# Two-layer graph kernel on one core: left scores through memory, a third adjacency buffer, degrees from layer 1, last pair by tile

### Which function is being tuned?

```python
deg = maximum((adj != 0).sum(-1), 1)
h = relu(layernorm(x))                      # layer 1
attn_a, attn_b = sigmoid(concat[adj @ h, h] @ Wa.T + ba), the same with Wb, bb
hs = h @ W_sa; s_left = hs @ a_sa[:256]; s_right = hs @ a_sa[256:]
e = where(adj != 0, exp(-leaky_relu(s_left[:, None] + s_right[None, :], 0.01)), 0)
x = x + sigmoid(attn_a * ((e / (e.sum(1) + 1e-5)) @ hs) + attn_b * (adj @ (h @ W_gcnb) + b_gcnb))
h = relu(layernorm(x))                      # layer 2
a_norm = rsqrt(deg) * (adj + eye) * rsqrt(deg)      # deg is a column on both sides: (adj + eye) / deg
x = x + relu((a_norm @ h + h) @ W + b)
```

### What does the change do?

The left scores of pair 0 are still spread with a matmul; those of pairs 1 to 6 and 7 to 12 are written from `srw` to HBM and read back with a partition stride of zero into `slw`, in two groups. x and weights are split over both queues with x first, `turn(1)` and `project(0)` come behind `dense(0)`, and the filler matmuls (`keep_busy`) are dealt out anew. `stage` serves as a third buffer of the adjacency in layer 2. The degree column is taken from `neighbours` of layer 1, its reciprocals are made once, and the self term carries the weight `(1/deg + 1) * wmax`. The last pair of layer 2 is multiplied, finished and stored tile by tile.

```diff
+    SPREAD = [(1, 7), (7, PAIRS)]
+        adj1 = [adjT[1][:], adjT[0][:], stage[:]....rearrange("p (u e i v) -> p u e i v", u=PAIRS, e=2, v=2)]
 # sync
-            for k, w in enumerate((W_sa, W_g)):
-                sp.dma_start(wsg[k], ...)
-            load_x(sp, 0, (2, 3))
+            load_x(sp, 0, (0, 1))
+            sp.dma_start(wsg[0], W_sa...)          # scalar's queue: load_x(act, 0, (2, 3)), then W_g
+            def spread_left(g):
+                a, b = SPREAD[g]
+                sp.wait_ge(srw_ok, b)
+                sp.dma_start(bass.AP(sl_store.tensor, 2 * P * a, [[1, P], [P, 2 * (b - a)]]), srw[:, 2 * a:2 * b, 3],
+                             allow_slow_non_contiguous=True).then_inc(sl_out[g], 16)
+                sp.wait_ge(sl_out[g], 16)
+                sp.dma_start(slw[:, a:b], bass.AP(sl_store.tensor, 2 * P * a, [[0, P], [2 * P, b - a], [1, 2 * P]])
+                             ).then_inc(sl_in[g], 16)
+            spread_left(0); keep_adj(0); spread_left(1); keep_adj(1) ... keep_adj(10)
+            sp.wait_ge(tr_ok, NC * PAIRS)
             for k in range(2, PAIRS):
                 for c, (u0, u1) in enumerate(CHUNKS):
-                    sp.wait_ge(part_done[c], k - 1)
-                    dst = adjT[(k + 1) % 2][:, u0:u1]...
+                    if k >= 3:
+                        sp.wait_ge(part_done[c], k - 2)
+                    dst = adj1[k % 3][:, u0:u1]...
 # gpsimd, score_parts
-                for e in range(2):
-                    ins = pool.tensor_scalar(diag[:, e], ident[:], srw[:, 2 * i + e, 3:4], None, ALU.mult)
 # scalar
-                if s < PAIRS:
-                    left(s)
+                if s == 0:
+                    left_first()
+                act.activation(degs[:, 2 * m:2 * m + 2], accA[m % 2][:]...[:, :, 0], ACT.Copy)    # in gated_b
 # tensor
-                        dst = bank(accA[m % 2], e)[:, 0:D + 2]
-                        pe.matmul(dst, w, HI[:, t, G0:HIW], start=(t == 0), stop=False)
-                        ins = pe.matmul(dst, w, LO[:, t, D:LOW], start=False, stop=(t == TILES - 1))
+                        dst = bank(accA[m % 2], e)
+                        pe.matmul(dst[:, 0:D + 4], w, HI[:, t, ONE:HIW], start=(t == 0), stop=False)
+                        ins = pe.matmul(dst[:, 2:D + 4], w, LO[:, t, D:LOW], start=False, stop=(t == TILES - 1))
-            keep_busy(10)
+            keep_busy(8)
             spread_weights(0, 3, 1)
-            keep_busy(10)
+            keep_busy(4)
             turn(0)
-            keep_busy(6)
-            turn(1)
-            project(0)
+            keep_busy(16)
             for s in range(PAIRS):
                 dense(s)
-                if s < 2:
+                if s == 0:
+                    project(0)
+                    turn(1)
                     keep_busy(4)
-                widen(s)
+                    widen_first()
                 if s + 2 < PAIRS:
                     turn(s + 2)
+                if s < 4:
+                    keep_busy(6)
 # tensor, layer 2: dst has D columns, not D + 1; weights from adj1[k % 3]; the order before the third pair
-            pooled(0, LAST - 2); pooled(1, LAST - 2); turn1(LAST); pooled(0, LAST - 1); pooled(1, LAST - 1)
-            dense1(LAST); pooled(2, 0..5); pooled(0, LAST); pooled(1, LAST); pooled(2, 6..12)
+            pooled(2, 0..1); turn1(LAST); pooled(2, 2..4); dense1(LAST); pooled(2, 5..7)
+            pooled(0, 10..12); pooled(1, 10..12); pooled(2, 8..12)
-            for k in range(3, PAIRS):
+            for k in range(3, LAST):
                 for u in range(PAIRS):
                     pooled(k, u)
+            for e in range(2):
+                pooled_tile(LAST, e)
 # vector, output
-                    dve.tensor_scalar(degm[:, e:e + 1], bank(acc, e)[:, D:D + 1], 1.0, None, ALU.max)
-                dve.tensor_tensor(wm[:], acc[:]..., hp, ALU.add)
-                dve.reciprocal(drp[:], degm[:])
-                dve.tensor_scalar(drw[:], drp[:], wmax[:, 3:4], None, ALU.mult)
+            def pooled_out(k, e):
+                dve.scalar_tensor_tensor(out=[wx, wm][k % 2][:, e], in0=bank([accA[1], accA[0], accE][k % 3], e)[:, 0:D],
+                                         scalar=drw[:, t:t + 1], in1=hpw[:, e], op0=ALU.mult, op1=ALU.add)
```

More of the change, by code:

```diff
@@ L102, in gnn_kernel @@
         w1l = sb("w1l", [P, HALVES, D], F16)
-        degm = sb("degm", [P, 2])
-        drp = sb("drp", [P, 2])
-        drw = sb("drw", [P, 2])
+        degs = sb("degs", [P, TILES])
+        degm = sb("degm", [P, TILES])
+        drp = sb("drp", [P, TILES])
+        drw = sb("drw", [P, TILES])
+        selfw = sb("selfw", [P, TILES])
         tcol = sb("tcol", [P, 2, 2])
@@ L175, in gnn_kernel @@
         wide = sem("wide")
-        sl_ok = sem("sl_ok")
+        left_ok = sem("left_ok")
+        sl_out = [sem(f"sl_out{g}") for g in range(len(SPREAD))]
+        sl_in = [sem(f"sl_in{g}") for g in range(len(SPREAD))]
         el_ok = sem("el_ok")
@@ L218, in gnn_kernel @@
         hi1_ok = sem("hi1_ok")
-        one1_ok = sem("one1_ok")
         lo1_ok = sem("lo1_ok")
-        adj_ld = [[sem(f"adj_ld{c}_{b}") for b in range(2)] for c in range(NC)]
+        adj_ld = [[sem(f"adj_ld{c}_{b}") for b in range(3)] for c in range(NC)]
         part_done = [sem(f"part_done{c}") for c in range(NC)]
@@ L227, in gnn_kernel @@
         tcol_ok = sem("tcol_ok")
-        deg_c = sem("deg_c")
+        degm_ok = sem("degm_ok")
         drp_ok = sem("drp_ok")
         drw_ok = sem("drw_ok")
-        pt_c = sem("pt_c")
+        selfw_ok = sem("selfw_ok")
+        tile_done = sem("tile_done")
         y_ok = sem("y_ok")
@@ L260, in out_count @@
         def out_count(k, b):
-            return 16 * sum(3 if ORDER[j] == LAST else 1 for j in range(k + 1) if j % 2 == b)
+            return 16 * sum({LAST: 3, LAST - 2: 2}.get(ORDER[j], 1) for j in range(k + 1) if j % 2 == b)
         block = ctx.enter_context(nc.Block())
@@ L279, in _ @@
             sp.dma_start(b1rep[:], bass.AP(b1.tensor, 0, [[0, P], [1, D]])).then_inc(rep_in, 16)
[L281 to L284, removed]
+            spread_left(0)
+            keep_adj(0)
+            spread_left(1)
+            for m in range(1, LAST - 1):
+                keep_adj(m)
             for b in range(2):
                 sp.wait_ge(stored[b], 16 * len(range(b, LAST - 1, 2)))
+            sp.wait_ge(tr_ok, NC * PAIRS)
             for k in range(2, PAIRS):
                 for c, (u0, u1) in enumerate(CHUNKS):
-                    sp.wait_ge(part_done[c], k - 1)
-                    dst = adjT[(k + 1) % 2][:, u0:u1].rearrange("p u e i v -> p (u e i v)").bitcast(U32)
-                    sp.dma_start(dst, adjT_store[ORDER[k], :, 256 * u0:256 * u1]).then_inc(adj_ld[c][k % 2], 16)
+                    if k >= 3:
+                        sp.wait_ge(part_done[c], k - 2)
+                    dst = adj1[k % 3][:, u0:u1].rearrange("p u e i v -> p (u e i v)").bitcast(U32)
+                    sp.dma_start(dst, adjT_store[ORDER[k], :, 256 * u0:256 * u1]).then_inc(adj_ld[c][k % 3], 16)
         @block.gpsimd
@@ L469, in first_halves, with left_first @@
                     act.activation(dst, src[:, e], ACT.Copy).then_inc(hi_ok, 1)
-            def left(i):
-                act.wait_ge(wide, i + 1)
-                act.activation(slw[:, i], pw[:, 256:512], ACT.Copy).then_inc(sl_ok, 1)
+            def left_first():
+                act.wait_ge(wide, 1)
+                act.activation(slw[:, 0], pw[:, 256:512], ACT.Copy).then_inc(left_ok, 1)
             def leaky(m, u):
@@ L477, in leaky @@
                 if n == 0:
-                    act.wait_ge(sl_ok, 1)
+                    act.wait_ge(left_ok, 1)
+                if u == 0 and m in [a for a, _ in SPREAD]:
+                    act.wait_ge(sl_in[[a for a, _ in SPREAD].index(m)], 16)
                 if m == 0:
@@ L538, in _ @@
             first_weights(1)
+            norm(1)
             for s in range(PAIRS + 5):
@@ L587, in store_out @@
                 m = ORDER[k]
+                if k == LAST:
+                    for e in range(2):
+                        act.wait_ge(o_ok, k + 1 + e)
+                        dst = bass.AP(out.tensor, (m * 64 + e) * D, [[QN * D, 4], [2 * D, QUAD], [1, D]])
+                        act.dma_start(dst, osb[k % 2][:, e]).then_inc(o_out[k % 2], 16)
+                    return
                 act.wait_ge(o_ok, k + 1)
@@ L634, in project @@
                 if i >= 1:
-                    pe.wait_ge(sl_ok, i)
+                    pe.wait_ge(srw_ok, i)
+                if i == 1:
+                    pe.wait_ge(left_ok, 1)
                 for e in range(2):
@@ L751, in pooled, with pooled_tile @@
                     for e in range(2):
[L752 to L755, removed]
+                        w = adj1[k % 3][:, u, e, :, v]
+                        dst = bank(SETS[k % 3], e)[:, 0:D]
+                        pe.matmul(dst, w, HI1[:, t, :], start=(t == 0), stop=False)
```

(111 more changed lines are left out.)

61 lines of the change are left out of this document (32 added, 29 removed).

### What did one profiled run look like?

How to read it: one execution, slowest core, us unless ns; L and a number is a source line. 1 busy time by engine, 2 the same in 40 slices (tenths; PEclk the granted TensorE clock), 3 DMA queues, 4 the chain that set the end, 5 groups by cost and what they waited for, 6 DMA issues and landing times.

```text
span 647.1 us, 13487 instructions
## 1 busy us (share of the span) xinstructions
PE 617.8 (95%) x5333; PEld 528.0 (82%) x5333; DVE 438.2 (68%) x869; ACT 365.3 (56%) x877; POOL 271.5 (42%) x378
## 2 busy tenths in 40 slices
PE   6777999999999999999999999999999799999994
PEld 3445677888888888888888888888888688888883
DVE  4577665799999898989898988988752323122131
ACT  2566676779888787878787777879632000000000
POOL 3547463355435162435353366313134253425331
PEclk9798999999999999999999999999999999999998
DMA  8904572397364554656563644000010365555521
GB/s 201 194 4 131 81 170 44 50 195 180 51 164 89 124 142 74 156 80 160 73 164 53 164 50 58 2 1 2 1 51 2 115 244 172 171 161 178 183 76 32
DMA packets 38549, 68.62 MB, mean 106 GB/s; under 512 B 3159, under 2 KB 30809, under 8 KB 37079
## 3 DMA queue, kind: packets, MB, share of 16 engines
q0 software_dynamic: 28544, 22.15, 23.6%
q1 hardware_dynamic: 7906, 41.68, 19.8%
q10 hardware_dynamic: 2037, 3.94, 2.3%
HBM read 67.74 MB, written 22.15 MB: 139 GB/s over the span
## 4 chain that ended last, share of the span: by engine, by line
PE 87%; POOL 4%; DVE 3%; issue 2%; DMA 1%; ACT 1%; ACTq 0%; POOLq 0%; DVEq 0%
PE accE L703 11%; PE accE L705 11%; PE accA L682 11%; PE accE L704 11%; PE accA L683 11%; PE accA L755 8%; PE accA L754 8%; PE accE L754 4%; PE accE L755 4%; POOL diag L337 1%; PE tp L610 1%; POOL stage L317 1%; PE pw L726 1%; PE pw L727 1%; PE pw L728 1%
## 5 line engine op out<-in xcount | busy, mean ns | idle before, releaser
L703 PE MATMUL accE<-HI,Z 128*128 128x257 f16 x676 | 184.3, 273 | 0.0
L705 PE MATMUL accE<-HI,E 128*128 128x257 f16 x676 | 184.1, 272 | 0.0
L704 PE MATMUL accE<-LO,Z 128*128 128x256 f16 x676 | 183.9, 272 | 0.0
L485 ACT ACTIVATE Z<-LO,sr 128x256 f32<-128x256 f32 x338 | 151.3, 497 | 40.0 <-PE accE L705 40.0
L682 PE MATMUL accA<-HI,adjT 128*128 128x258 f16 x676 | 154.1, 273 | 0.0
L683 PE MATMUL accA<-LO,adjT 128*128 128x258 f16 x676 | 154.0, 273 | 0.0
L494 ACT ACTIVATE Z<-Z,sr 128x256 f32<-128x256 f32 x338 | 150.2, 497 | 0.1
L945 DVE TENSOR_TENSOR E<-Z 128x512 bf16<-128x512 f32 x169 | 140.7, 832 | 5.8
L939 DVE TENSOR_TENSOR Z<-adjT,Z 128x512 f32<-128x512 bf16 x169 | 120.3, 712 | 18.8 <-ACT Z L494 18.6
L755 PE MATMUL accA<-LO,adjT 128*128 128x256 f16 x468 | 103.5, 273 | 0.0
L754 PE MATMUL accA<-HI,adjT 128*128 128x257 f16 x468 | 103.5, 273 | 0.0
(11 more groups left out here) (116 smaller groups left out, 761.6 us busy)
## 6 DMA issues: line engine op xcount, KB each, us to landing
adjT_store<-adjT SPq DMA_DIRECT2D x11, 1664.0 KB, 6.7
adjT<-adjT_store SPq DMA_DIRECT2D x11, 896.0 KB, 4.7
stage<-in_adj_dram POOLq DMA_DIRECT2D x48, 192.0 KB, 5.0
adjT<-adjT_store SPq DMA_DIRECT2D x11, 768.0 KB, 6.3
stage<-in_adj_dram POOLq DMA_DIRECT2D x36, 224.0 KB, 8.1
out_dram<-late ACTq DMA_DIRECT2D x12, 256.0 KB
stage<-in_adj_dram POOLq DMA_DIRECT2D x12, 223.5 KB, 9.7
xs<-in_x_dram SPq DMA_DIRECT2D x5, 256.0 KB, 6.0
```

What stands on the lines that cost most here:

```text
L485: ins = act.activation(Z[:, n % RING, v], slw[:, m], ACT.Relu, bias=sr99[:, t:t + 1], scale=1.0 - SLOPE)
L703: pe.matmul(dst[:, 0:D + 1], zhi, HI[:, t, 0:D + 1], start=(t == 0), stop=False)
L704: pe.matmul(dst[:, 0:D], zhi, LO[:, t, 0:D], start=False, stop=False)
L705: ins = pe.matmul(dst[:, 0:D + 1], zlo, HI[:, t, 0:D + 1], start=False, stop=(t == TILES - 1))
```

### What were the times without the change?

| what | value |
|---|---|
| median of three runs | 654.1 us |
| the profiled execution's own time | 648.95 us |
| its span | 647.1 us, mean granted clock 0.986 |
| PE busy, whole span | 617.8 us (95%) |
| 19.30 to 65.00 us: PE, DVE, ACT, POOL busy | 37.03, 30.63, 27.25, 29.39 us of 45.70 us |
| 65.00 to 101.00 us: PE, ACT busy | 35.67, 24.41 us of 36.00 us |
| 101.00 to 480.00 us: PE busy, matmuls | 379.00 us, 3439 |
| 500.00 to 530.00 us: PE busy, matmuls, granted clock | 26.14 us, 227, 0.94 |
| 530.00 to 638.50 us: PE busy, matmuls, granted clock | 108.04 us, 986, 1.00 |
| 638.50 to 647.10 us: PE busy, DVE busy | 0.00, 2.27 us |

### What was predicted before the run?

The prediction took TensorE to bound the kernel, busy without a gap from 101 to 480 us. Head 7, reload 5 and tail 2 less 0.3 us for columns, about 14 us, take 654.1 to 640 us, range 632 to 647 us.

### Did it help?

Change in run time: -3.2%.

The changed kernel takes 634.07 us, the median of four runs (630.86 to 634.77); the kernel before takes 652.75 us (650.88 to 656.37). The ratio is 0.968, with a 95% interval of 0.963 to 0.973. The profiled execution took 634.38 us, its span is 632.5 us with a mean granted clock of 0.991.

The account below looks back on a forecast made before the run.

Parts of the forecast that it names:

- the three places: Head, reload in layer 2 and tail: gains of 7, 5 and 2 us forecast.
- The forecast sum of 14 us: Whole kernel: 7 + 5 + 2 - 0.3, about 14 us, the 0.3 us lost to changed matmul columns.
- The reload, 5 us: Layer 2, third pair's adjacency: a third buffer removes the 3.9 us wait and 1.1 us of lower clock.
- The tail, 2 us: Behind the last matmul: two half-size VectorE operations leave about 0.9 us of 2.8 us; 2 us taken.
- The 1.9 us of VectorE: Tail: 2.8 us from last matmul to VectorE's end shrink to about 0.9 us with two half-size operations.
- the transfer and the end behind it stay: Tail, after VectorE's last operation: the last store and the kernel's end take as long as before.
- The head, 7 us: Head: gain from dropping the left scores' matmul broadcast and its waits, including a little from the earlier first `dense`.
- the matmuls and waits of the spread at 15.1 us: Head, upper bound: twelve matmuls, 6.5 us, plus TensorE's waits of 7.1 us for `diag` and 1.5 us for ScalarE's copy.
- the ring: Before 65 us: TensorE, ScalarE and VectorE, each busy 60 to 80%; other waits expected to take up about half.
- its sentence on the other side: Head: ring or arrivals set the steps, scattered score stores delay adjacency transfers; 657 us; slower given 0.03.
- The start of the first `dense`, "a little": Head: the first `dense` starts earlier and gives a little, counted within the 7 us.
- the fillers: Head: 24 new filler matmuls of 0.11 us each, 2.6 us, expected to fall partly on the path.

### Why was the prediction right and where it was wrong?

The prediction named the three places and the direction, faster by about 14 us to 640 us with a range of 632 to 647 us; measured are 634.07 us against 652.75 us, 18.7 us less. The main cause of the gain is that TensorE's waits and its extra matmuls went from the path in three places, and runs that take one piece back price them: the third adjacency buffer 5.9 us (with two buffers again the kernel took 639.97 us), the left scores through memory 4.1 us (with the matmul spread again 638.16 us), the last pair by tile 3.4 us (whole again it cost 627.75 against 624.37 us, on a base without the gap told of below). Those are 13.4 of the 18.7 us. What kept the gain from being larger is one new gap of TensorE: the small scattered store of the scores held up an adjacency load, and that cost 9.7 us (624.37 us with the same scores stored in whole lines).

The forecast sum of 14 us and the 14.6 us between the two profiled executions agree by luck: the head gave 4.2 us where 7 was forecast, the reload 5.9 us where it was 5, and the tail 4.3 us where it was 2.

**The reload, 5 us: right, in place and mechanism.** It was put together of the wait of 3.9 us and 1.1 us of lower clock. With two buffers again the wait came back at 3.9 us and the time rose by 5.9 us, 5.7 us in the trace.

**The tail, 2 us: one step failed.** The 1.9 us of VectorE came as forecast, 2.8 to 1.0 us: in the trace about 1.2 us of them are the degree chain and the addition of the self term that are made earlier now (2.8 to 1.6 us with the last pair whole), the rest the halved operations. The step that failed is "the transfer and the end behind it stay". Only one tile of the last pair is left to store behind the last matmul, 128 KB instead of 256 KB, and from VectorE's end to the end of the span are 3.7 us instead of 6.2 us. With the last pair whole again they are 6.3 us. Nothing runs beside the last transfer, so its length is on the path; its 128 packets are 1 KB instead of 2 KB long, and whether the bytes or the packets' length set the time was not separated. The tail gave 4.3 us by the two traces.

**The head, 7 us: 4.2 us in the traces, the sum of two mistakes that partly offset each other.** The prediction bounded the matmuls and waits of the spread at 15.1 us and took about half, since other waits would take up the rest. They did not. With the scores stored in whole lines (a run that leaves out their right order), the spread through memory was worth 13.8 us (638.16 to 624.37 us) against the spread by matmul. Part of that is a term that the prediction did not have: from 19.3 to 65 us the granted clock was 0.93 with the matmul spread and 1.00 without it, some 3 us by an estimate from these two figures. The other 10 us or so are matmuls and waits, two thirds of the bound and not half. TensorE's waits for `diag` were 6.5 us with the matmul spread, and no wait in the ring of more than 1.3 us took their place.

What took the gain back was a new wait that stood in the prediction only in its sentence on the other side, that the small scattered stores of the scores hold up the adjacency loads. It was named there as a way to a slower kernel and priced at nothing in the sum. The store of six pairs' scores is 1536 words of 4 bytes. It landed after 11.2 us for 6 KB, and the adjacency load of pair 1 beside it took 21 us. VectorE waited 8.8 us for that load, TensorE 6.8 us for VectorE, and behind the gap TensorE ran 7.0 us at the 1.2 GHz level. With the same transfer as 128 lines of 288 bytes it landed in 4.5 us, the gap and the low clock were gone, and the kernel took 624.37 us: 9.7 us less. The gap and half of the 7.0 us are 10.3 us, and the last pair's first `unit` matmul came 10.1 us earlier. What was changed between the two runs is the form of that store. The bulk transfers beside it (0.79 MB of scores read back, 1.7 MB of adjacency stored) stayed, so that they alone do not make the gap. They do lengthen the load: the last of its four transfers landed 7.5 us behind the third in the changed kernel, 5.1 us with the whole lines and 1.1 us in the kernel before, where no such transfer was under way any more. So the words made the load late and the bulk transfers, held back by the words until 64.9 us, fell on its end; what share of the wait each has was not measured. The faster head made the load urgent, too: VectorE was ready for it at 69.3 us, where the kernel before took it up at 81.7 us.

The Trainium skill, "DMA: Bandwidth & Descriptors", section "Rules for kernel authors", says that a non-contiguous last dimension becomes one descriptor for each element, and to rearrange it. The trace agrees: the profile's page counts 6299 packets under 512 bytes in the changed kernel and 3484 with the whole lines, 2815 fewer, where two stores of 1536 words became two of 128 lines.

**The start of the first `dense`, "a little": near.** It came 3.1 us earlier (19.3 to 16.2 us). With the matmul spread 0.8 us of that was left at the end of layer 1, by the traces, where TensorE waited 6.5 us for `diag` (7.1 us before the change); with the whole-line store the order of the head and its filler matmuls together were worth 2.1 us (626.43 against 624.37 us). What the fillers cost by themselves no run shows.

**The base.** Of the 18.7 us, 14.6 are in the two profiled executions. By the traces they are 0.8 us of the head's new order, 3.4 us of the spread through memory, 5.9 us of the third buffer and 4.3 us of the tail. The other 4 us are that the kernel before ran slower in its timed runs than in its profiled one (648.95 us), at a mean granted clock of 0.976 to 0.984 in seven further runs of 650.5 to 658.1 us, where the profiled one had 0.986. Which piece of the change brought these 4 us was not isolated. A gap may draw a longer or a shorter stretch of low clock from one execution to the next: behind a gap of 7.3 us the clock was low for 3.3 us in one kernel, and behind the gap of 6.8 us for 7.0 us in another. That this explains the slower timed runs is argued, and no trace of one of them shows it.

### What carries over to other kernels?

Before sending a column of scalars through memory, count its packets and look at what else is in flight: a transfer of 6 KB in 4-byte words cost 9.7 us here through a load that shared the DMA engines, while with six times the bytes in whole lines TensorE had no gap. When a broadcast in a ring of engines is taken away, look for which of the ring's waits were its own before discounting the gain, and for the low clock that goes with them. And the last store of a kernel is priced by its size: halve what is left behind the last matmul, not only the operations ahead of it.

### What did the runs show of the hardware?

- A transfer of one queue slows that of another. Adjacency packets of 896 bytes took 431 ns each while the scattered words were under way and 114 ns behind them; in the kernels without words they took 88 to 100 ns. From 50 to 65 us the DMA engines' share was full with either form of the store, 1.07 with the words and 1.01 with the lines, and they moved 73 GB/s with the words and 172 GB/s with the lines. The Trainium skill, "DMA: Bandwidth & Descriptors", section "Queues, rings and completion order", has each engine go round its queues packet by packet, and these rows agree with it; that the word packets took the turns is a reading of them and was not tested by itself.
- A gap of TensorE costs more than itself: behind the one of 6.8 us TensorE ran 7.0 us at half clock, behind the one of 3.9 us at the reload 2.9 us before the change and 3.4 us with two buffers again. With the first one gone the last pair's first `unit` matmul came 10.1 us earlier.
- The kernels with smaller gaps also spread less. The three with whole-line stores, whose longest gap of TensorE behind its first 5 us is 2.1 us, spread by 0.5, 1.0 and 1.3 us between four runs, the changed kernel with its gap of 6.8 us by 3.9 us, and the kernel before by 7.6 us between seven runs.
- The end of a kernel depends on its last store: 6.2 to 6.3 us from VectorE's last operation to the end of the span with 256 KB, and 3.7 to 3.8 us with 128 KB.
